# Fused patch embedding, attention and LSTM experts on 8 cores: PSUM banks of each batch's embedding, order of the early loads, and where batch 1 is transposed

### What is the reference?

```python
patches = img.reshape(B, 3, 14, 14, 14, 14).transpose(0, 2, 4, 1, 3, 5).reshape(B, 196, 588)
tokens = einsum("bsd,hd->bsh", patches, W) + b
h = concatenate([concatenate([cls, tokens], 1) + pos, txt], 1)   # (4, 709, 128)
x = layernorm(h)
qkv = x @ w_qkv + b_qkv                       # 8 heads of 16
attn = softmax(q @ k.T * scale + rel_bias)    # (4, 8, 709, 709)
x1 = layernorm(x + attn @ v @ w_out + b_out)
h = h + layernorm(x1 + mlp(x1))               # gelu, 128 -> 512 -> 128
h = h + moe(layernorm(h))                     # top 2 of 8 LSTM experts; the 4 batches are the time steps
```

### What does the change do?

The batches' embeddings get their own PSUM banks: batch 1 all in bank 1, batch 2 in bank 6, batch 3 in bank 7. The wait of embeddings 2 and 3 on DVE's reads goes; a wait for all four reads is put ahead of the values of batch 0, which use banks 6 and 7. The transposes of batch 0 stand ahead of embedding 3, those of batch 1 ahead of the projections of batch 0, and they go to banks 0 and 1. The loads of positions and additions move to ACT's queue ahead of the patches of batch 1; text 2 and the row vectors (now 90 partitions in place of 128) move ahead of the projections' weights. ACT and DVE norm batch 2 earlier, and POOL spreads the queries of batch 0 ahead of its own work on batch 2.

```diff
--- before.py
+++ after.py
@@ -84,8 +84,8 @@
     return [round(c * (T - NQ) / (CORES - 1)) for c in range(CORES)]
 
 
-def every_partition(ap, n):
-    return bass.AP(tensor=ap.tensor, offset=0, ap=[[0, P], [1, n]])
+def every_partition(ap, rows, n):
+    return bass.AP(tensor=ap.tensor, offset=0, ap=[[0, rows], [1, n]])
 
 
 def allocate(nc, ctx, spec, prefix):
@@ -430,7 +430,7 @@
         PIECES_N = (B - DENSE) * len(PIECES)
         CUT = BANK // P
 
-        turn_banks, kq_banks, v_banks = (ps[:, n * BANK:(n + 2) * BANK] for n in (2, 4, 6))
+        kq_banks, v_banks = (ps[:, n * BANK:(n + 2) * BANK] for n in (4, 6))
         TURN, AV = 4 * BANK, 6 * BANK
         closing_bank = ps[:, 7 * BANK:8 * BANK]
         block = ctx.enter_context(nc.Block())
@@ -460,9 +460,12 @@
             if kind == KEYS_B:
                 engine.wait_ge(S["k_lo_ready"], b + 1)
 
+        def turn_banks(b):
+            return ps[:, 2 * BANK:4 * BANK] if b == 0 else ps[:, 0:2 * BANK]
+
         def tokens_psum(b, t):
 
-            first = (0, 2 * BANK, 3 * BANK)[t] if b == 0 else (b % 2) * BANK + t * HID
+            first = (0, 2 * BANK, 3 * BANK)[t] if b == 0 else (None, 1, 6, 7)[b] * BANK + t * HID
             return ps[:, first:first + HID]
 
         def scores_at(n):
@@ -504,18 +507,16 @@
             sp.dma_start(w_tok[:, FULL, :], d["tok_W"][:, FULL, :]).then_inc(S["weights_in"], 16)
             sp.dma_start(patches[:, 0, MIDDLE, :], d["patches"][0][:, MIDDLE, :]).then_inc(patches_in[0], 16)
             sp.dma_start(w_tok[0:LAST_ROWS, PCH - 1, :], d["tok_W"][0:LAST_ROWS, PCH - 1, :]).then_inc(patches_in[0], 16)
-            sp.dma_start(pos, d["pos"]).then_inc(S["vectors_early"], 16)
-            sp.dma_start(add, d["add"]).then_inc(S["vectors_early"], 16)
             load_text(sp, 0)
             sp.dma_start(keep["ident"][:], d["ident"]).then_inc(S["ident_in"], 16)
             load_text(sp, 1)
+            load_text(sp, 2)
+            sp.dma_start(keep["rows"][0:NQ, :], every_partition(d["rows"], NQ, ROWS_N)).then_inc(S["rows_in"], 16)
             sp.dma_start(s["w_qkv"][:], d["w_qkv"]).then_inc(S["qkv_in"], 16)
             sp.dma_start(s["w_q"][:], d["w_q"]).then_inc(S["qkv_in"], 16)
             sp.dma_start(keep["cols"][:], d["cols"]).then_inc(S["cols_in"], 16)
             sp.dma_start(s["head_of"][:], d["head_of"]).then_inc(S["heads_in"], 16)
-            load_text(sp, 2)
             load_text(sp, 3)
-            sp.dma_start(keep["rows"][:], every_partition(d["rows"], ROWS_N)).then_inc(S["rows_in"], 16)
             for i in range(RT):
                 sp.dma_start(s["bias"][:, i, :], d["bias"][:, i, :]).then_inc(bias_in[i], 16)
 
@@ -552,6 +553,8 @@
         def _(act):
             act.dma_start(patches[:, 0, EARLY, :], d["patches"][0][:, EARLY, :]).then_inc(S["patches_early"], 16)
             act.dma_start(patches[0:LAST_ROWS, 0, PCH - 1, :], d["patches"][0][0:LAST_ROWS, PCH - 1, :]).then_inc(patches_in[0], 16)
+            act.dma_start(pos, d["pos"]).then_inc(S["vectors_early"], 16)
+            act.dma_start(add, d["add"]).then_inc(S["vectors_early"], 16)
             for b in range(1, B):
                 load_patches(act, b)
 
@@ -587,7 +590,7 @@
             def copy_tokens(b):
 
                 act.wait_ge(S["n1_turned"], b + 1)
-                act.activation(xT[:, b % 2, :], turn_banks[:, 0:PLACES * P], ACT.Copy).then_inc(S["xT_ready"], 1)
+                act.activation(xT[:, b % 2, :], turn_banks(b)[:, 0:PLACES * P], ACT.Copy).then_inc(S["xT_ready"], 1)
 
             def keep_dense(b):
 
@@ -623,10 +626,10 @@
             apply(0)
             copy_tokens(0)
             apply(1)
+            apply(2)
+            copy_tokens(1)
             act.wait_ge(S["cols_in"], 16)
             keep_dense(0)
-            apply(2)
-            copy_tokens(1)
             copy_values(0)
             keep_dense(1)
             copy_values(1)
@@ -725,8 +728,8 @@
             own_text(3)
             keep_own(1)
             norm_terms(3)
+            spread_queries(0)
             keep_own(2)
-            spread_queries(0)
             keep_own(3)
             spread_queries(1)
             prepare_closing(pool, keep, c, C)
@@ -910,8 +913,6 @@
                             ins = part(t, k, first, m)
                 else:
                     pe.wait_ge(patches_in[b], 32)
-                    if b >= 2:
-                        pe.wait_ge(S["tokens_read"], b - 1)
                     for t, (first, m) in tiles:
                         for k in range(PCH):
                             ins = part(t, k, first, m)
@@ -943,9 +944,7 @@
                 pe.wait_ge(S["normed_act"], b + 1)
                 if b == 0:
                     pe.wait_ge(S["ident_in"], 16)
-                else:
-                    pe.wait_ge(S["xT_ready"], b)
-                turn_normed(b, turn_banks, 0, PLACES).then_inc(S["n1_turned"], 1)
+                turn_normed(b, turn_banks(b), 0, PLACES).then_inc(S["n1_turned"], 1)
 
             def project_dense(b):
                 pe.wait_ge(S["xT_ready"], b + 1)
@@ -958,6 +957,8 @@
                 queries(b, kq_banks, TPAD).then_inc(S["kq_psum"], 1)
                 if b >= 1:
                     pe.wait_ge(S["v_ready"], b)
+                else:
+                    pe.wait_ge(S["tokens_read"], B)
                 project_values(b, v_banks, 0, NT).then_inc(S["v_psum"], 1)
 
             def project_piece(f):
@@ -991,8 +992,6 @@
                 gi, i = divmod(n, G_TILES)
                 b, g = divmod(gi, GROUPS)
                 if n == 0:
-                    pe.wait_ge(S["tokens_read"], B)
-                if n == 1:
                     pe.wait_ge(S["xT_ready"], DENSE)
                 if n % RT == 0:
                     pe.wait_ge(S["q_spread"], b + 1)
@@ -1043,11 +1042,12 @@
                 pe.wait_ge(S["oT_ready"], gi + 1)
                 pe.matmul(sums_psum, s["head_sum"][:], s["oT"][:, gi % 2, :], start=True, stop=True).then_inc(S["sum_psum"], 1)
 
-            for b in range(B):
+            for b in range(3):
                 embed(b)
             turn_dense(0)
+            embed(3)
+            turn_dense(1)
             project_dense(0)
-            turn_dense(1)
             project_dense(1)
             scores(0)
             for n in range(N + TURN_LAG + 2):
```

### What does the profiler show before the change?

The page is one execution under the profiler, slowest core; times in us unless marked ns, Lnnn a source line. Parts: engine busy times, 40 slices in busy tenths (PEclk is TensorE's granted clock), DMA queues, the critical chain, the costliest instruction groups (busy, mean ns, idle before and its releaser), DMA issues. The chain is left out here.

```text
span 193.3 us, 4432 instructions; the slowest of 8 cores (191.0 to 193.3 us)
## 1 busy us (share of the span) xinstructions
PE 166.2 (86%) x1503; PEld 148.8 (77%) x1503; DVE 123.8 (64%) x443; ACT 115.4 (60%) x314; POOL 76.4 (40%) x164
## 2 busy tenths in 40 slices
PE   0993988677799899999895999779799999999993
PEld 0993976565777788978774899669598888999991
DVE  4006775294674778796666823786979799955343
ACT  0200318786685587659840699837488778756561
POOL 0022866762501084124132242673736355334231
PEclk9997599999999999999999559999999999999999
DMA  6999993477630369940000000000000000000000
GB/s 173 249 303 285 224 302 117 123 177 157 155 112 3 81 175 280 288 203 3 0 3 0 0 5 0 2 0 3 0 0 0 5 13 0 3 0 10 3 0 21
DMA packets 7272, 16.81 MB, mean 87 GB/s; under 512 B 1746, under 2 KB 3426, under 8 KB 6994
## 3 DMA queue, kind: packets, MB, share of 16 engines
q1 hardware_dynamic: 6290, 14.11, 26.1%
q10 hardware_dynamic: 960, 2.43, 4.3%
HBM read 13.44 MB, written 0.18 MB: 70 GB/s over the span
## 5 line engine op out<-in xcount | busy, mean ns | idle before, releaser
L1207 ACT ACTIVATE e_gate<-ps,k_b 128x181 f32<-128x181 f32 (+3 forms) x120 | 39.1, 379 | 15.9 <-PE ps L1406 14.4
L1406 PE MATMUL ps<-k_n2T,k_Wi 128*128 128x90 f32 (+1 forms) x240 | 43.9, 281 | 0.0
L1406 PEld LDWEIGHTS ps<-k_n2T,k_Wi 128*128 128x128 f32 x240 | 40.2, 205 | 0.2
L1405 PE MATMUL ps<-e_start,k_Wh 128*128 128x181 f32 (+1 forms) x128 | 33.1, 341 | 2.6 <-DVE e_start L1311 2.6
L900 PE MATMUL ps<-f_w_tok,f_shared 128*128 128x128 f32 (+5 forms) x120 | 19.2, 339 | 8.3 <-DMA f_shared<-in_patches 5.3
L900 PEld LDWEIGHTS ps<-f_w_tok,f_shared 128*128 128x128 f32 (+5 forms) x120 | 18.8, 216 | 8.5 <-DMA f_w_tok<-in_tok_W 5.2
L1266 POOL TENSOR_TENSOR e_ig<-e_gate 128x181 f32<-128x181 f32 (+2 forms) x24 | 11.4, 476 | 32.4 <-ACT e_gate L1207 32.4
L1405 PEld LDWEIGHTS ps<-e_start,k_Wh 128*128 128x128 f32 x128 | 19.3, 191 | 5.1 <-DVE e_start L1311 3.4
L656 ACT ACTIVATE f_logits<-f_logits,f_top 120x709 f32<-120x709 f32 x18 | 16.0, 890 | 11.5 <-DVE f_top L834 11.4
L1005 PE MATMUL ps<-f_kS,f_q_hi 128*120 128x512 f32 (+1 forms) x48 | 17.5, 366 | 1.3 <-DVE f_top L834 0.9
L834 DVE CUSTOM_DVE_ANT_0 f_logits<-ps,f_bias 120x709 f32<-120x709 f32 x18 | 15.9, 893 | 3.6 <-issue 3.6
(11 more groups left out here) (155 smaller groups left out, 357.6 us busy)
## 6 DMA issues: line engine op xcount, KB each, us to landing
k_Wi<-in_Wi SPq DMA_DIRECT2D x1, 2048.0 KB, 10.0
k_Wh<-in_Wh SPq DMA_DIRECT2D x1, 2048.0 KB, 16.9
f_bias<-in_bias SPq DMA_DIRECT2D x6, 332.3 KB, 15.5
f_shared<-in_patches ACTq DMA_DIRECT2D x3, 574.0 KB, 10.0
k_Wh<-in_text SPq DMA_DIRECT2D x4, 384.0 KB, 14.2
f_kS<-f_k_hi SPq DMA_DIRECT2D x8, 177.5 KB, 2.8
f_kS<-f_k_lo SPq DMA_DIRECT2D x8, 177.5 KB, 3.0
k_w_mlp<-in_w_mlp SPq DMA_DIRECT2D x2, 256.0 KB, 4.2
```

Source lines behind the costliest of these rows:

```text
L1207: act.activation(gate(u, g), gate_psum(u, g), ACT.Tanh if g == GG else ACT.Sigmoid, bias=keep["b"][:, UNITS[u][1], g:g + 1]).then_inc(S["g ...
L1405: pe.matmul(out, keep["Wh"][:, e, cols], begin(u, H), start=True, stop=False)
L1406: ins = pe.matmul(out[:, 0:x.shape[1]], keep["Wi"][:, e, cols], x, start=st == 0, stop=True)
```

### How fast was the old version?

| before | |
|---|---|
| time, 3 runs | 195.74 us (195.38 to 197.8) |
| the profiled execution | 195.39 us, its span 193.3 us on the slowest core (191.0 to 193.3) |
| busy share of the span: PE, DVE, ACT, POOL | 86%, 64%, 60%, 40% |
| PE busy in the stretches 15-20, 20-25, 25-30, 30-35, 35-40 us | 2.43, 5.00, 3.99, 3.33, 4.59 us |
| PE busy in the stretch 45-50 us | 4.52 us |
| granted TensorE clock in 10-15, 15-20, 20-25, 25-30 us | 1.00, 0.71, 0.61, 1.00 |
| DMA in 10-15 and 15-20 us, share and rate | 0.98, 295 GB/s; 0.93, 284 GB/s |
| size of one load: positions, additions, one batch's text | 192, 192, 384 KB |
| size of one batch's patches (two loads) | 574 + 90 KB |

### What was predicted before the run?

The prediction took the first 39 us to be bound by PE waiting in a chain of loads and norms. A front shift of about 3 us, carried to the end, gave 195.7 - 3.1 = 192.6 us, range 190.8 to 194.8.

### Faster or slower?

Slower: a run takes 0.57% more time than it did.

| | before | after |
|---|---|---|
| time, median | 196.50 us, 20 runs (195.23 to 197.94) | 197.76 us, 20 runs (196.5 to 213.28) |
| ratio, 95% interval | | 1.0057 (1.0031 to 1.0083) |
| the profiled execution, its span | 195.39 us, 193.3 us | 197.81 us, 196.0 us |
| spans of the eight cores | 191.0 to 193.3 us | 191.1 to 196.0 us |

The kernel became 0.57% slower, some 1.1 us, where 3.1 us less was forecast. (Three of the 20 runs, that of 213.28 us among them, were disturbed and are left out of the ratio.)

What follows compares the result with a forecast made beforehand.

Steps and rivals of the forecast that it cites:

- The wait of 3.04 us for the bank: PE idle from 14.5 us, after embeddings 0 and 1, until DVE has read batch 0; forecast as removed.
- text 0 comes 2 to 3 us earlier: Load queue: with 384 KB no longer ahead of it, at 295 GB/s shared by two queues, text 0 lands earlier.
- With text 0 the norm of batch 0 comes 2 to 3 us earlier: Front chain: text 0 some 2 to 3 us earlier brings the norm of batch 0 with it.
- The patches come 1 to 2 us later: Added cost: patches behind the moved 384 KB; embedding 1 starts 1 to 2 us later, PE may idle there.
- The projections of batch 0 at 27 us, 2.2 us earlier: PE: embedding 2 at 15.7 us, batch 0's transposes behind it, embedding 3 ending near 26 us, then these projections.
- The early transposes of batch 1 take ACT's copy out of the path: Ahead of batch 1's projections: these start at about 32 us, not 34.94.
- The new wait ahead of the values should be over: PE's added wait ahead of the values: forecast over by the time low keys and query spread come 3 us earlier.
- the first scores were forecast about 3 us earlier: Before first scores (38.59 us): batch 1's low keys (39.65) and batch 0's query spread (38.49) both come about 3 us earlier.
- From the first scores on nothing hangs on an absolute time: Rest of the kernel: order of work unchanged, so the front's shift carries to the end, 195.7 - 3.1 = 192.6 us.
- The way to no gain that the prediction named: Strongest rival: patches of batches 1 to 3 so late that embedding 3 ends at 27.5 us; 195.2 us; no own chance.
- the gain of the reordering that it left standing: Within the no-gain case: only the reordering pays, giving 195.2 us.

### Why was the prediction wrong?

The main cause of the outcome: the change moved PE's wait instead of taking it away. Positions and additions, 384 KB, went from ahead of text 0 to ahead of the patches of batch 1, and the loads are one full pipe: the DMA share over 5 to 30 us is 0.94 to 0.98 on the eight cores before and 0.96 to 0.99 after. Over the eight cores text 0 landed 4.6 us earlier (11.6 for 16.2 us) and the patches of batch 1 landed 3.4 us later (14.7 for 11.3 us). Before, PE's wait for the bank ended at 17.9 us, with two embeddings left to do; after, its wait for the patches ended at 14.7 us, with three left. So the embeddings ended 1.8 us later (27.59 for 25.74 us), the projections of batch 0 started 0.8 us later, and the first scores 0.9 us later, close to the 1.1 us of the measured time.

Nor did the early text bring the norm of batch 0 forward by as much: it was done at 22.6 us in place of 23.7. In the programs of POOL and DVE, work on batch 1 stands ahead of the last steps of that norm. In all ten profiles, on 79 of 80 cores within 0.05 us, the norm ended 4.5 us behind the landing of text 1 or 2.9 us behind the end of embedding 1, whichever was later. In either place the 384 KB hold up one of the two: text 1 before (19.2 us), embedding 1 after (19.7 us).

Without these 384 KB the changed kernel reached the first scores 2.9 us earlier and took 195.73 us in place of 197.76, or 0.9968 of the kernel before in place of 1.0057. That is a bound on what the loads cost, not all of the explanation: the same loads moved in the kernel before cost nothing that can be measured (1.0016), and moved back in the changed kernel they cost more (1.0205). There text 1 landed at 20.5 us, PE stood 4.4 to 6.3 us for the norm, and embedding 3, whose patches had landed, stood behind the transposes in PE's program and could not fill that wait. With banks of their own in place and the norms in their old order, none of the four combinations of load order and PE's order was faster than the kernel before: new loads and new order 1.0054, new loads and old order 1.0030 (0.9988 to 1.0072), old loads and old order 1.0060, old loads and new order 1.0208. Not run by themselves: the banks alone, text 2 and the row vectors ahead, POOL's spread of the queries ahead, and a program in which DVE and POOL norm batch 0 ahead of their work on batch 1.

The Trainium skill, page "DMA: Bandwidth & Descriptors", section "Issuing engines are not separate DMA queues", says that loads issued from different engines run on the same 16 DMA engines and interleave, so that spreading them over issuers saves only issue time. The trace agrees: with 384 KB moved from one issuer to the other the rate over 5 to 30 us is 263 to 277 GB/s on the eight cores, 270 to 283 before.

Point by point:

- The wait of 3.04 us for the bank goes, and text 0 comes 2 to 3 us earlier: the wait went, and text 0 landed 3.7 us earlier on core 1. But the wait was not worth 3 us. With banks of their own, the old order of the loads and PE's old order, the transposes of batch 0 came 0.5 us earlier, since they hang next on the norm of batch 0.
- With text 0 the norm of batch 0 comes 2 to 3 us earlier: this step failed. The norm came 1.1 us earlier over the eight cores and 0.3 us later on core 1. It hangs on text 1 and on embedding 1 too, which the prediction did not have in its chain.
- The patches come 1 to 2 us later: this term of the sum failed too, it was too small. Embedding 1 started 2.8 us later over the eight cores (14.7 for 11.9 us) and 4.2 us later on core 1 (15.27 for 11.05 us). Embedding 2 was to start at 15.7 us on core 1; it started at 20.3 us. Embedding 3 was to end at 26 us and ended at 27.8.
- The projections of batch 0 at 27 us, 2.2 us earlier: they came at 28.7 us on core 1, 0.6 us earlier than before, and over the eight cores 0.8 us later.
- The early transposes of batch 1 take ACT's copy out of the path: true for the place of the transposes, but ACT and DVE were also made to norm batch 2 ahead of that copy and of the keys of batch 0, and stood for its scale (2.63 us on ACT of core 1). With that undone the projections of batch 1 followed those of batch 0 by 4.9 us in place of 6.0. The prediction did not see this wait.
- The new wait ahead of the values should be over: 0.66 us on core 1 after, small as forecast, but 2.15 us on one core when the order of the loads, of the norms and of PE's work were as before.
- On core 1 the first scores were forecast about 3 us earlier, at 35.6 us, and came at 39.55. Of these 4.0 us, 1.7 arose ahead of the projections of batch 0, 1.3 between those of batch 0 and of batch 1, and 1.0 behind them, where PE ran at the lower clock (4.9 us from first to last for the projections of batch 1, 3.2 before).
- From the first scores on nothing hangs on an absolute time, so the shift is carried to the end: true of the work (first to last scores 53.6 us before and after), not of the clock. In the profile after, three cores have a stretch at the lower clock near 140 us which costs them 2.2 us, and none before. Over the runs of the changed kernel the mean clock was 0.959 and the mean of all spans 193.8 us; in those of the kernel before that were made beside the first experiments, 0.965 and 193.1 us. Why this stretch falls on some cores is open: the time of the first scores does not tell it (it was there with first scores at 37.0 us and absent at 40.4).
- The mean of all spans follows the front better than the slowest core does. In seven of the eight experiments its difference to the kernel before, run beside it, is within 0.6 us of the difference at the first scores, in the eighth (loads and norms' order back) within 1.2 us. How much of a shift reaches the slowest core stays in part open: with the norms' order back the first scores came as before the change, and the time was still 1.0054.
- The way to no gain that the prediction named, patches so late that embedding 3 ends at 27.5 us, is what happened: 27.8 us on core 1. Even the gain of the reordering that it left standing, half a microsecond, did not come.

### What carries over to other kernels?

A wait for a buffer can be priced only with the next wait behind it: ask when the successor's other inputs are ready before crediting the idle time, and follow each input through the program of the engine that makes it, as work on a later batch may stand ahead of it there. Where the loads' share is near 1, moving bytes forward for one reader moves them back for another, so write the new landing time of every load behind the moved one. And on an in-order engine, work placed behind a wait cannot fill that wait. Embedding 3 behind transposes that waited for a late norm put the projections 7 us behind the transposes in place of 2; where PE was busy throughout, the same order made no difference that could be measured.

### What was not expected of the hardware?

- The 384 KB ahead of the patches delayed them unevenly. On the eight cores the patches of batch 1 landed 0.6 to 5.1 us later, 3.4 us on average; the bytes alone are 1.4 us at 277 GB/s, the highest rate of the changed kernel over 5 to 30 us.
- The same expert code on the same kernel took 85.2 to 85.7 us on cores without and 87.6 to 87.8 us on cores with the low clock near 140 us. A gain of 1 us in the front can be lost to this on the slowest of eight cores: with first scores at 37.9 us on average, as before, one kernel was still at 1.0054.
